# One attention kernel: the order of a reciprocal, of early statistics and of the mask's columns

## The chip, the core and the metric

The kernel runs on one core of a Trainium2 chip. Its time is the time on the device in microseconds. The core has five engines that run side by side and wait for each other by semaphores: TensorE (PE; its weight loads are shown as PEld), VectorE (DVE), ScalarE (ACT), GpSimd (POOL) and SyncE (SP), which here issues all DMAs in the order in which they are written.

## The reference, cut to what matters

Six blocks follow each other over 16 sequences of 1,024 tokens with 256 features. The first three make the input of the part that the change touches; it is the last three:

```python
x = x + 0.5 * _L1_ffn_ref(_layernorm(x, axis=-1), ...)      # "prep"
x = x + _L1_attn_ref(_layernorm(x, axis=-1), ...)           # attention
x = x + 0.5 * _L1_ffn_ref(_layernorm(x, axis=-1), ...)      # "post"

def _L1_attn_ref(x, Wq, Wk, Wv, Wo):                        # 16 heads of 16 features
    q, k, v = (proj(Wq), proj(Wk), proj(Wv))
    q = _apply_rope(q, cos, sin)
    k = _apply_rope(k, cos, sin)
    scores = jnp.einsum('bhqd,bhkd->bhqk', q, k) * scale
    scores = jnp.where(causal[None, None], scores, -jnp.inf)
    attn = jax.nn.softmax(scores, axis=-1)
    out = jnp.einsum('bhqk,bhkd->bhqd', attn, v)
    return jnp.einsum('bsd,ed->bse', out, Wo)
```

`_L1_ffn_ref` is a base matrix plus, for each token, two of eight low-rank products chosen by a gate.

## The kernel before

Three stages ran one after the other in the profiled execution: `mix_programs` (tiles `t_...`, to about 600 us), a short prologue, and `sequence_programs` (tiles `s_...`), which takes the rest. Other programs stand behind flags and did not run. In `sequence_programs` one iteration works on four sequences at once: the attention of sequence b, the blocks before attention of b + 1 ("prep": statistics, normalizing, routing, q and k with their rotation, V), those after attention of b - 1 ("post": output projection `wo`, statistics, routing, output), and the load and first statistics of b + 2 ("early"). Iterations for b = 1 to 13 are one loop, those at both ends are written out; TensorE's are all written out.

Attention goes in 48 steps, numbered s. A step is (head group hg of 4 heads, query chunk qc of 512, key block kb of 128): each head group has 4 steps for the first query chunk and 8 for the second, the last four of either being on the diagonal. 32 steps of 48 are on it. In a step TensorE makes the scores of 4 heads two steps ahead of their use (`score`), ScalarE exponentiates them in two halves (`exps`), and TensorE multiplies with V (`weigh_v`, which also adds up the denominators in an extra column). The scores' matmuls have 96 rows, and `quarters` (L173) cuts each into four, one for each 32 of the 128 columns of the array, that is for 32 keys; they stand side by side in the array. On a diagonal block, `off` columns of queries are left out, and a mask is added by four further matmuls (`mask` by the identity, 128 columns).

What else each engine does stands in tables by step: `PREP` for b + 1, `POST` for b - 1, `EARLY` for b + 2, `COPY_AT` for the copies of finished sums out of PSUM (n-th slot: hg, qc), `HALF` for the reciprocal and the scaling of the first two head groups, `LOAD_AT` for loads. Each engine's `iteration` goes through the steps and does its own share of each entry in a fixed order, so all engines are in-order queues:

- The denominators are moved by SP (`move_sums`) from the copied sums into `den`. VectorE's `invert` ("recip") waits for that. SP's `spread_recip` stores the reciprocal to DRAM, waits for the store, and loads it back spread over the partitions; VectorE's `scale` multiplies the sums with it into `attn`; the matmuls of "wo" wait for `attn`. Half 0 is done inside the iteration, half 1 in the next iteration, from `POST`.
- `rows(b, hg)` loads the q and k rows of a head group (seven DMAs, 1.5 MB). That of head group 1 stands at the end of SP's iteration before; its scores are due at step 12.
- "v" copies of VectorE bring V out of the bank `prep.bank`; the third is at step 46, the fourth at step 48 (`TAIL`). `weigh_v` of the next sequence's step 0 waits for the fourth.
- "stats" and "norm": VectorE makes mean and variance, POOL the reciprocal standard deviation, VectorE the normalized rows, and TensorE transposes them ("turn").

Of the kernel before, what the change touches and what calls it, by code (L numbers as in the profile page):

```python
# [43 lines left out]
P = 128  # L44
# [17 lines left out]
QC = 512  # L62
NQC = S // QC
KQ = QC // P
# [460 lines left out]
def moe_programs(m, io, const, stage, src, dst, done):  # L525
# [167 lines left out]
PREP = {  # L693
    0: [("stats", 1)], 1: [("turn", 0)], 2: [("turn", 1), ("norm", 1)], 4: [("turn", 2)], 5: [("turn", 3)],
    6: [("zg", 0)], 7: [("zg", 1), ("bias", 0)], 12: [("zg", 2)], 13: [("zg", 3)],
# [8 lines left out]
POST = {  # L704
    3: [("recip", 1)], 7: [("scale", 1)],
    8: [("wo", 0)], 9: [("wo", 1)], 10: [("wo", 2), ("stats", 0)], 11: [("wo", 3)], 12: [("stats", 1), ("norm", 0)],
# [13 lines left out]
HGSTEPS = STEPS // NHG  # L720
# [143 lines left out]
def sequence_programs(m, io, const, shifted, tallied=False, after=None):  # L864
# [113 lines left out]
    def sync(sp):  # L978
# [86 lines left out]
        def iteration(b, p, q, e):  # L1065
            for s in range(STEPS + 1):
# [8 lines left out]
                if e is not None and s in LOAD_AT:  # L1075
                    load(e, LOAD_AT[s])
                if b is not None and s in (HGSTEPS, 2 * HGSTEPS):
                    rows(b, s // HGSTEPS + 1)
# [10 lines left out]
                if q is not None:  # L1089
                    for kind, h in POST.get(s, ()):  # L1090
                        if kind in BANKED:
                            bank_b.next()
                        if kind == "store":
# [3 lines left out]
                            sp.dma_start(dram_at(x_out, q)[:, half, :], at(x, q % 3)[:, half, :]).then_inc(x_stored[h], 16)  # L1097
            if p is not None:
                rows(p, 1)

# [4 lines left out]
    def tensor(pe):  # L1105
# [68 lines left out]
        def score(b, s):  # L1174
            hg, qc, kb = SLOT_OF[s]
            off = max(kb - KQ * qc, 0) * P
            if hg == 0 and kb == 0:
                pe.wait_ge(first_loaded[qc], (b + 1) * per_rows)
            if s == 2 * HGSTEPS:
                pe.wait_ge(rows_loaded[0], (b + 1) * per_rows)  # L1180
            if hg % 2 and s % HGSTEPS == 0:
                pe.wait_ge(rows_loaded[1], (b * 2 + hg // 2 + 1) * per_rows)
            for p in range(2):

                pe.wait_ge(exped[p], b * STEPS + s + 1)
                for j in range(2):
                    h = 2 * p + j
                    last = quarters(pe, s_tile[p][:, j, off:QC], k_rows[:, hg % 2, h, kb * P:(kb + 1) * P],
                                    q_rows[:, hg % 2, h, qc * QC + off:(qc + 1) * QC], True, kb < KQ * qc)
                    if kb >= KQ * qc:  # L1190

                        last = quarters(pe, s_tile[p][:, j, off:off + P], mask[:], identb[:], False, True)
                last.then_inc(scored[p], 1)
# [113 lines left out]
    def gpsimd(pool):  # L1307
# [41 lines left out]
        def iteration(b, p, q, e):  # L1349
            for s in range(STEPS + 1):  # L1350
                if e is not None:
                    for kind, k in EARLY.get(s, ()):
                        side_item(prep, bank_a, kind, k, e)
                if p is not None:
                    for kind, k in PREP.get(s, ()):
                        side_item(prep, bank_a, kind, k, p)
                if q is not None:
                    for kind, k in POST.get(s, ()):
                        side_item(post, bank_b, kind, k, q)
                        if kind == "scale":  # L1360
                            check_range(q)

        pool.memset(identb[:], 0.0)
# [17 lines left out]
    def vector(dve):  # L1381
# [139 lines left out]
        def iteration(b, p, q, e):  # L1521
            for s in range(STEPS + 1):
                if b is not None and s in COPY_AT:
                    copy_sums(b, COPY_AT[s])
                if e is not None:
                    for kind, k in EARLY.get(s, ()):
                        side_item(prep, bank_a, kind, k, e)
                if p is not None:
# [9 lines left out]
                if b is not None and s in HALF:  # L1538
                    kind, c = HALF[s]
                    if kind == "recip":  # L1540
                        invert(b, c)
                    else:
                        scale(b, c)

        dve.wait_ge(weights, 16 * 10)
# [166 lines left out]
```

## Time and profile before

| | us |
|---|---|
| median of 3 runs | 3200.2 |
| lowest and highest | 3192.45, 3208.44 |
| the profiled execution | 3206.55 |
| its span, first to last instruction | 3204.7 |
| TensorE, matmuls | busy 2851.0 (89%) |
| VectorE | busy 1437.8 (45%) |
| ScalarE | busy 1588.7 (50%) |
| GpSimd | busy 944.1 (29%) |
| DMA queue of SP | 30.4% of 16 engines |

The profile is one execution, taken instruction by instruction. Busy time is the union of an engine's instructions. Matmuls are pipelined: their starts are recorded, their ends modelled, so that the distance from one start to the next says more than the duration. In the rows "idle before <-" names what ended an engine's wait. The granted clock of TensorE has two levels, 1.00 (2.4 GHz) and 0.50 (1.2 GHz); its mean over the run was 0.964.

### The profile page before, as it was taken

What the parts mean: (1) busy time and instruction counts of PE and PEld (TensorE: products, weight loads), DVE (VectorE), ACT (ScalarE), POOL (GpSimd) and SP (SyncE); (2) the same over time, 40 slices, a digit from 0 to 9 for tenths busy, and PEclk for the clock granted to TensorE, in tenths of its full rate; (3) what the DMA queues carried; (4) which work ended last, traced back from release to release, by engine and by line L of the source; (5) the groups of instructions that cost most, each with busy time, mean ns of one, the idle gap of its engine ahead of it and who ended that gap; (6) DMA issues with size and microseconds to landing.
All of it is one profiled execution on the core that took longest, in us unless ns stands there. A gap on an engine that the chain in (4) does not pass through costs nothing.

```text
span 3204.7 us, 111781 instructions
## 1 busy us (share of the span) xinstructions
PE 2851.0 (89%) x46420; PEld 1543.8 (48%) x46420; DVE 1437.8 (45%) x5208; ACT 1588.7 (50%) x2211; POOL 944.1 (29%) x721
## 2 busy tenths in 40 slices
PE   7999899458999999999999999999999999999874
PEld 4665556224354545444444545454545454545442
DVE  4666666432443535354444444444434353535222
ACT  2233232115756556556565655556565555655650
POOL 3434343221414132322323232324141413232200
PEclk9999999779999999999999999999999999999986
DMA  2121211213424242424243333424242424242420
GB/s 84 53 65 52 65 52 59 68 41 76 122 58 123 56 114 63 111 69 118 72 100 79 92 102 68 118 61 126 58 118 57 120 56 115 63 110 71 106 55 17
DMA packets 189969, 257.46 MB, mean 80 GB/s; under 512 B 20672, under 2 KB 167232, under 8 KB 180288
## 3 DMA queue, kind: packets, MB, share of 16 engines
q1 hardware_dynamic: 189504, 250.72, 30.4%
q8 instruction: 357, 5.85, 0.8%
q14 instruction: 108, 0.88, 0.1%
HBM read 156.27 MB, written 84.93 MB: 75 GB/s over the span
## 4 chain that ended last, share of the span: by engine, by line
issue 27%; PE 26%; DMA 7%; POOL 7%; SPq 4%; ACT 4%; DVE 4%; POOLq 1%; DVEq 0%; ACTq 0%
PE s_post_bank L177 9%; PE s_s_tile L177 7%; PE s_prep_bank L177 5%; PE s_o_bank L1209 5%; DMA recip<-s_recip 3%; DMA s_recip_rows<-recip 2%; ACT s_probs L1284 2%; POOL s_x L1322 2%; DMA s_den<-s_odd_num 2%; SPq L1000 2%; POOL s_turned_qk L1331 1%; POOL s_part L1341 1%; SPq L1049 1%; POOL s_prep_rstd L195 1%; ACT s_part L1275 1%
## 5 line engine op out<-in xcount | busy, mean ns | idle before, releaser
L1284 ACT ACTIVATE s_probs<-s_s_tile 128x1024 f32<-128x1024 f32 (+3 forms) x1536 | 1159.8, 812 | 826.0 <-PE s_s_tile L177 815.1
L177 PE MATMUL s_s_tile<-s_q_rows,s_k_rows 96*32 96x512 bf16 (+3 forms) x12288 | 765.5, 329 | 75.7 <-ACT s_probs L1284 71.3
L1209 PE MATMUL s_o_bank<-s_probs,s_v 128*32 128x512 f32 (+3 forms) x6144 | 635.4, 487 | 0.6 <-issue 0.4
L177 PEld LDWEIGHTS s_s_tile<-s_q_rows,s_k_rows 96*32 96x32 bf16 x12288 | 311.8, 96 | 411.2 <-ACT s_probs L1284 243.4
L177 PE MATMUL s_s_tile<-s_identb,s_mask 128*32 128x128 bf16 x8192 | 414.9, 221 | 0.2 <-issue 0.2
L388 ACT ACTIVATE t_silu<-t_psG,t_b_ig 128x512 f32<-128x512 f32 x128 | 88.0, 687 | 376.5 <-PE t_psG L319 376.5
L177 PE MATMUL s_prep_bank<-s_prep_xnT,s_w_qk 128*32 128x512 f32 x2048 | 249.9, 609 | 21.0 <-DVE s_rope L1479 20.2
L177 PEld LDWEIGHTS s_s_tile<-s_identb,s_mask 128*32 128x32 bf16 x8192 | 230.3, 98 | 42.0 <-issue 23.8
L346 PE MATMUL t_psY<-t_w_so,t_silu 128*128 128x256 f32 x1024 | 237.7, 392 | 0.0
L319 PE MATMUL t_psG<-t_xnT,t_w_ig 128*128 128x512 f32 x512 | 227.2, 597 | 0.8 <-ACT t_xnT L379 0.8
L1466 DVE TENSOR_TENSOR s_x<-s_post_bank,s_x 128x512 f32 (+1 forms) x128 | 88.6, 692 | 280.8 <-PE s_post_bank L177 280.7
L346 PEld LDWEIGHTS t_psY<-t_w_so,t_silu 128*128 128x128 f32 x1024 | 197.7, 195 | 31.2
L177 PE MATMUL s_post_bank<-s_w_o,s_attn 128*32 128x256 f32 x2048 | 145.5, 432 | 65.9 <-DVE s_attn L1519 63.0
L1322 POOL TENSOR_TENSOR s_x<-s_x,s_half_b 128x2048 f32 (+1 forms) x32 | 146.1, 4566 | 165.3 <-DVE s_post_xn L200 137.8
L1209 PEld LDWEIGHTS s_o_bank<-s_probs,s_v 128*32 128x32 f32 x6144 | 157.3, 110 | 76.8 <-issue 1.8
L1330 POOL TENSOR_TENSOR s_turned_qk<-s_rope 128x512 f32<-128x512 f32 x64 | 81.8, 1277 | 365.6 <-DVE s_rope L1479 365.4
L193 POOL TENSOR_TENSOR s_prep_var_eps<-s_prep_moments,c_eps 128x4 f32<-128x4 f32 x64 | 12.9, 202 | 563.0 <-DVE s_prep_moments L187 563.0
L1336 POOL TENSOR_TENSOR s_rest<-s_turned_qk,s_part 128x1024 f32<-128x1024 f32 x64 | 137.2, 2144 | 110.4 <-ACT s_part L1270 110.4
L1341 POOL TENSOR_TENSOR s_part<-s_rest,s_part 128x1024 bf16<-128x1024 f32 x64 | 137.4, 2147 | 91.3 <-ACT s_part L1275 88.4
L1466 DVE TENSOR_TENSOR s_x<-s_prep_bank,s_x 128x512 f32 (+1 forms) x64 | 44.3, 692 | 259.2 <-PE s_prep_bank L177 259.2
L319 PEld LDWEIGHTS t_psG<-t_xnT,t_w_ig 128*128 128x128 f32 x512 | 98.0, 192 | 111.3 <-issue 109.7
L177 PEld LDWEIGHTS s_prep_bank<-s_prep_xnT,s_w_qk 128*32 128x32 f32 x2048 | 60.4, 110 | 165.8 <-issue 110.6
(160 smaller groups left out, 3764.4 us busy)
## 6 DMA issues: line engine op xcount, KB each, us to landing
parts<-s_part SPq DMA_DIRECT2D x192, 256.0 KB, 2.3
s_q_rows<-parts SPq DMA_DIRECT2D x96, 256.0 KB, 4.7
s_q_rows<-parts SPq DMA_DIRECT2D x160, 128.0 KB, 3.0
s_k_rows<-parts SPq DMA_DIRECT2D x48, 384.0 KB, 7.0
t_x<-x SPq DMA_DIRECT2D x32, 512.0 KB, 4.4
x_mix<-t_x_out SPq DMA_DIRECT2D x32, 512.0 KB, 3.2
s_x<-x_mix SPq DMA_DIRECT2D x32, 512.0 KB, 4.6
s_recip_rows<-recip SPq DMA_DIRECT2D x64, 256.0 KB
```

Source lines behind the costliest of these rows:

```text
L177: last = pe.matmul(out[cols], weights[:, cols], moving, start=start, stop=stop, skip_group_check=True)
L319: last = pe.matmul(psG[f % 2][:], w_ig[:, c, f * P:(f + 1) * P], xnT[:, c, :], start=(c == 0), stop=(c == DC - 1))
L346: last = pe.matmul(psY[t // 2][:, t % 2, :], silu[:, f, t * P:(t + 1) * P], w_so[:, f, :], start=(f == 0), stop=(f == FC - 1))
L388: act.activation(silu[:, f, :], psG[f % 2][:], ACT.Silu, bias=b_ig[:, f:f + 1]).then_inc(gate_silu, 1)
L1000: sp.dma_start(buf[slot * HD:(slot + n) * HD, k, :, :].rearrange("r h t -> r (h t)"), dram_at(parts_r, b)[a, c * HD:(c + n) * HD, span]).t ...
L1209: last = pe.matmul(o_bank[n % 2][32 * h:32 * h + 32, off:QC], v[:, col:col + 32], probs[:, s % 2, h, off:QC], start=(kb == 0), stop=(kb >= ...
L1284: act.activation(probs[:, s % 2, 2 * p:2 * p + 2, off:QC], s_tile[p][:, :, off:QC], ACT.Exp, scale=float(HD) ** -0.5).then_inc(exped[p], 1)
L1322: pool.tensor_tensor(at(x, b % 3), at(x, b % 3), row_bcast(half_b[:], TS, [P, TS, D]), ALU.add).then_inc(side.biased, 1)
L1330: pool.tensor_tensor(turned_qk[:, 0, :], rope[:, 0, :], rope[:, 2, :], ALU.subtract)
L1336: pool.tensor_tensor(rest[:], turned_qk[:], part[0][:], ALU.subtract).then_inc(rest_ready, 1)
L1341: pool.tensor_tensor(part[2][:], rest[:], part[1][:], ALU.subtract).then_inc(part_ready[2], 1)
L1466: dve.tensor_tensor(tiles, side.bank[:].rearrange("p (t d) -> p t d", t=2), tiles, ALU.add)\
```

## The change

It has three parts, all within `sequence_programs`.

1. In `POST` the reciprocal of half 1 goes from step 3 to step 0, its scaling from step 7 to step 6. On SP the rows of head group 1 are loaded at step 0, after `spread_recip`, and no longer at the end of the iteration before. In `PREP`, `stats` 1 goes from step 0 to step 1, behind the reciprocal on VectorE.
2. `EARLY` items come last in a step on VectorE and POOL, in place of ahead of `PREP`. At step 46 `stats` 0 is thus behind the third V copy.
3. The mask of a diagonal block is written first, and only over the columns that a quarter masks (32, 64, 96 and 128 of them); the scores are added, without the columns that are masked in a whole quarter (0, 32, 64 and 96 of them).

```diff
 PREP = {
-    0: [("stats", 1)], 1: [("turn", 0)], 2: [("turn", 1), ("norm", 1)], ...
+    1: [("turn", 0), ("stats", 1)], 2: [("turn", 1), ("norm", 1)], ...
 POST = {
-    3: [("recip", 1)], 7: [("scale", 1)],
+    0: [("recip", 1)], 6: [("scale", 1)],
...
-                if b is not None and s in (HGSTEPS, 2 * HGSTEPS):
+                if b is not None and s in (0, HGSTEPS, 2 * HGSTEPS):
                     rows(b, s // HGSTEPS + 1)
...
-            if p is not None:
-                rows(p, 1)
...
-                    last = quarters(pe, s_tile[p][:, j, off:QC], k_rows[:, hg % 2, h, kb * P:(kb + 1) * P],
-                                    q_rows[:, hg % 2, h, qc * QC + off:(qc + 1) * QC], True, kb < KQ * qc)
-                    if kb >= KQ * qc:
-
-                        last = quarters(pe, s_tile[p][:, j, off:off + P], mask[:], identb[:], False, True)
+                    keys, queries = k_rows[:, hg % 2, h, kb * P:(kb + 1) * P], q_rows[:, hg % 2, h, :]
+                    if kb < KQ * qc:
+                        last = quarters(pe, s_tile[p][:, j, :], keys, queries[:, qc * QC:(qc + 1) * QC], True, True)
+                    else:
+
+                        for c in range(0, P, 32):
+                            pe.matmul(s_tile[p][c:c + 32, j, off:off + c + 32], mask[:, c:c + 32], identb[:, 0:c + 32],
+                                      start=True, stop=False, skip_group_check=True)
+                        for c in range(0, P, 32):
+                            last = pe.matmul(s_tile[p][c:c + 32, j, off + c:QC], keys[:, c:c + 32],
+                                             queries[:, qc * QC + off + c:(qc + 1) * QC],
+                                             start=False, stop=True, skip_group_check=True)
...
             for s in range(STEPS + 1):
-                if e is not None:
-                    for kind, k in EARLY.get(s, ()):
-                        side_item(prep, bank_a, kind, k, e)
                 if p is not None:
...
+                if e is not None:
+                    for kind, k in EARLY.get(s, ()):
+                        side_item(prep, bank_a, kind, k, e)
```

SP's queue at the turn from one iteration to the next, before (`s_k_rows` and `s_q_rows` by L1000 are the rows of head group 1, L1055 the reciprocal's stores, L1062 its spread):

```order
L1044 DMA s_den<-s_odd_num 16x1x128
L1049 DMA s_num<-s_odd_num 16x512 x4
L1000 DMA s_q_rows<-parts 16x4096 x2
L1000 DMA s_q_rows<-parts 32x4096 x2
L1000 DMA s_k_rows<-parts 48x4096
L1000 DMA s_k_rows<-parts 32x4096
L1000 DMA s_k_rows<-parts 16x4096
L1055 DMA recip<-s_recip 8x4x128 x2
L1062 DMA s_recip_rows<-recip 128x1x512 x2
L1042 DMA s_den<-s_num 16x1x128 x2
```

The same place after:

```order
L1044 DMA s_den<-s_odd_num 16x1x128
L1049 DMA s_num<-s_odd_num 16x512 x4
L1055 DMA recip<-s_recip 8x4x128 x2
L1062 DMA s_recip_rows<-recip 128x1x512 x2
L1000 DMA s_q_rows<-parts 16x4096 x2
L1000 DMA s_q_rows<-parts 32x4096 x2
L1000 DMA s_k_rows<-parts 48x4096
L1000 DMA s_k_rows<-parts 32x4096
L1000 DMA s_k_rows<-parts 16x4096
L1042 DMA s_den<-s_num 16x1x128 x2
```

The seven row loads moved behind the reciprocal's stores and its spread, and stay ahead of the next denominators' move.

VectorE's queue from step 46 to the end of the turn, before (`s_v` are the V copies, `s_odd_num` the copy of the last sums):

```order
L187 BN_AGGR s_prep_moments<-s_prep_stats 128x2 x4
L1482 REGISTER_ALU
L1486 REGISTER_ALU
L1488 COPY s_v<-s_prep_bank 128x16x16 x2
L1398 ISA
L200 TENSOR_SCALAR s_prep_xn<-s_x,s_prep_moments,s_prep_rstd 128x256 x4
L1495 REGISTER_ALU
L1503 COPY s_odd_num<-s_o_bank 128x512
L1482 REGISTER_ALU
L1488 COPY s_v<-s_prep_bank 128x16x16 x2
```

The same place after:

```order
L1493 COPY s_v<-s_prep_bank 128x16x16 x2
L1397 ISA
L184 ISA
L184 BN_STATS s_prep_stats<-s_x 128x6
...
L187 BN_AGGR s_prep_moments<-s_prep_stats 128x2 x4
L1403 ISA
L200 TENSOR_SCALAR s_prep_xn<-s_x,s_prep_moments,s_prep_rstd 128x256 x4
L1500 REGISTER_ALU
L1508 COPY s_odd_num<-s_o_bank 128x512
L1487 REGISTER_ALU
L1493 COPY s_v<-s_prep_bank 128x16x16 x2
```

The statistics moved behind the third V copy; the normalizing, the copy of the last sums and the fourth V copy follow as before.

TensorE's queue at one masked head, before (`s_identb,s_mask` is the mask, the other the scores):

```order
L177 MATMUL s_s_tile<-s_q_rows,s_k_rows 32x512 x4
L177 MATMUL s_s_tile<-s_identb,s_mask 32x128 x4
```

The same head after:

```order
L1192 MATMUL s_s_tile<-s_identb,s_mask 32x32
L1192 MATMUL s_s_tile<-s_identb,s_mask 32x64
L1192 MATMUL s_s_tile<-s_identb,s_mask 32x96
L1192 MATMUL s_s_tile<-s_identb,s_mask 32x128
L1195 MATMUL s_s_tile<-s_q_rows,s_k_rows 32x512
L1195 MATMUL s_s_tile<-s_q_rows,s_k_rows 32x480
L1195 MATMUL s_s_tile<-s_q_rows,s_k_rows 32x448
L1195 MATMUL s_s_tile<-s_q_rows,s_k_rows 32x416
```

The mask moved ahead of the scores, and both have fewer columns; the number of matmuls is the same.

## Rows read from the trace of the kernel before

**Rows 1.** Page, part 1: busy us, share of the span, instructions of each engine.
```profile
PE 2851.0 (89%) x46420; PEld 1543.8 (48%) x46420; DVE 1437.8 (45%) x5208; ACT 1588.7 (50%) x2211; POOL 944.1 (29%) x721
```

**Rows 2.** By stretch: us, PE, PEld, DVE, ACT, POOL busy, PEclk, DMA share, GB/s.
```profile
892.50:895.50 3.00, 3.00 (x37) 1.84 (x32) 0.00 (x0) 0.00 (x0) 0.00 (x0) 0.50 0.02 5
2561.60:2568.30 6.70, 5.84 (x72) 3.44 (x76) 1.41 (x2) 1.18 (x2) 0.00 (x0) 0.50 0.01 2
2111.00:2250.00 139.00, 132.98 (x2584) 68.70 (x2576) 63.25 (x235) 85.02 (x116) 44.59 (x32) 1.00 0.38 95
```

**Rows 3.** Waits of the whole run: us in total, times, longest us.
```profile
PE s_s_tile L177 <- ACT s_probs L1284: 71.3, 185, 0.6
PE s_post_bank L177 <- DVE s_attn L1519: 63.0, 16, 14.0
```

**Rows 4.** Chain of waits, 1920 to 1952 us: start, us, what.
```profile
1926.29 3.92 DMA s_den<-s_odd_num
...
1932.92 0.35 SPq L1000
...
1939.36 4.89 DMA recip<-s_recip
...
1944.92 4.71 DMA s_recip_rows<-recip
```

**Rows 5.** Timeline of TensorE at the first `wo`: start, us, engine, line, operation.
```profile
1946.91 1.03 PE L1209 MATMUL s_o_bank<-s_probs,s_v 128*32 128x512 f32 x8
1951.14 3.30 PE L177 MATMUL s_post_bank<-s_w_o,s_attn 128*32 128x256 f32 x32 [3.19 <-DVE s_attn L1519]
...
1955.58 1.91 PE L177 MATMUL s_post_bank<-s_w_o,s_attn 128*32 128x256 f32 x32
```

**Rows 6.** Chain of waits after the last sequence, 3104 to 3125 us.
```profile
3105.50 1.73 DMA s_den<-s_odd_num
3107.25 0.52 SPq L1049
...
3109.71 0.71 SPq L1055
...
3117.37 1.24 DVE s_attn L1519
```

**Rows 7.** Timeline of TensorE: masked heads with 512 and with 128 columns.
```profile
1960.17 0.40 PE L177 MATMUL s_s_tile<-s_q_rows,s_k_rows 96*32 96x512 bf16 x4
1960.39 0.24 PE L177 MATMUL s_s_tile<-s_identb,s_mask 128*32 128x128 bf16 x4
1960.45 0.40 PE L177 MATMUL s_s_tile<-s_q_rows,s_k_rows 96*32 96x512 bf16 x4
...
2005.28 0.24 PE L177 MATMUL s_s_tile<-s_q_rows,s_k_rows 96*32 96x128 bf16 x4
2005.33 0.24 PE L177 MATMUL s_s_tile<-s_identb,s_mask 128*32 128x128 bf16 x4
2005.39 0.24 PE L177 MATMUL s_s_tile<-s_q_rows,s_k_rows 96*32 96x128 bf16 x4
```

**Rows 8.** Timelines of VectorE, then TensorE, at the turn between two sequences.
```profile
1920.94 1.41 DVE L184 BATCH_NORM_STATS2 s_prep_stats<-s_x 128x6 f32 x4 [0.34 <-issue]
...
1922.87 0.76 DVE L1488 COPY s_v<-s_prep_bank 128x256 f32<-128x256 f32 x2
1924.28 1.38 DVE L200 TENSOR_SCALAR s_prep_xn<-s_x,s_prep_moments,s_prep_rstd 128x256 f32 x4 [0.65 <-POOL s_prep_rstd L195]
...
1926.18 0.75 DVE L1488 COPY s_v<-s_prep_bank 128x256 f32<-128x256 f32 x2
...
1920.81 1.90 PE L177 MATMUL s_prep_bank<-s_w_v,s_prep_xnT 128*32 128x256 f32 x32
...
1928.72 1.03 PE L1209 MATMUL s_o_bank<-s_probs,s_v 128*32 128x512 f32 x8
...
1937.31 0.66 PE L1124 MATMUL s_prep_bank<-c_ident,s_prep_xn 128*128 128x128 f32 x4
```

More of the change, by code:

```diff
@@ L693 @@
 PREP = {
-    0: [("stats", 1)], 1: [("turn", 0)], 2: [("turn", 1), ("norm", 1)], 4: [("turn", 2)], 5: [("turn", 3)],
+    1: [("turn", 0), ("stats", 1)], 2: [("turn", 1), ("norm", 1)], 4: [("turn", 2)], 5: [("turn", 3)],
     6: [("zg", 0)], 7: [("zg", 1), ("bias", 0)], 12: [("zg", 2)], 13: [("zg", 3)],
@@ L1524, in iteration @@
                     copy_sums(b, COPY_AT[s])
-                if e is not None:
-                    for kind, k in EARLY.get(s, ()):
-                        side_item(prep, bank_a, kind, k, e)
                 if p is not None:
@@ L1543, in iteration @@
                         scale(b, c)
+                if e is not None:
+                    for kind, k in EARLY.get(s, ()):
+                        side_item(prep, bank_a, kind, k, e)
         dve.wait_ge(weights, 16 * 10)
```

## Prediction

> **What bounds the kernel now.** I read the views in this order: the engines' shares on the page, the busy time by stretch, the waits, the chain of waits over one turn from one sequence to the next, and then the timelines of TensorE and VectorE at the places the diff names. In the page [rows 1] the reader is to see one engine well above the rest: TensorE busy 89%, ScalarE 50%, VectorE 45%. The stretch from 2111 to 2250 us, most of one iteration of the sequence loop, says it more sharply: TensorE is busy 132.98 of 139 us at clock 1.00 [rows 2]. So inside an iteration the time is the columns that TensorE streams, and what leaves its queue leaves the kernel. An iteration has one real hole, just before that stretch. TensorE waited 63.0 us in 16 waits for `attn` from VectorE, the longest 14.0 [rows 3]. One wait belongs to each sequence; the 14.0 is the last, where nothing else is left to do, so the other 15 are 49.0 us, 3.27 each.
>
> The chain [rows 4] shows what each of the 15 is made of. The denominators' move lands 3.92 us after it was issued; SP moves sums; from 1932.92 SP issues the seven row loads of head group 1; only at 1939.36 does it issue the second store of the reciprocal, which takes 4.89 us to land behind the rows' 1.5 MB; the spread takes 4.71 us more; VectorE scales, and TensorE's first `wo` starts at 1951.14 [rows 5]. Its last work before that (the `o_bank` group at 1946.91, whose successors start 0.86 us after such a group) ended at 1947.77. So the hole is 3.37 us against the 3.19 us that the row gives, since the record of a matmul ends some 0.18 us after its columns are through. The mean hole is thus 3.27 + 0.18 = 3.45 us. A second price follows it: that `wo` group takes 3.30 us where the next takes 1.91 [rows 5], and the granted clock there is 0.50, 1.2 GHz in place of 2.4 [rows 2].
>
> **Part 1: reciprocal at step 0, ahead of the rows.** Removed from the chain: the row loads' issue and most of the reciprocal's queueing. What the new chain takes is shown by the last sequence, which has no row loads [rows 6]: denominators' move 1.73 us; four moves of sums 2.46 us (3107.25 to 3109.71); stores, spread and their landings 7.66 us, to 3117.37. From the denominators' move to `scale` that is 11.87 us. That move was issued at 1926.29 and will be 2.66 us later (part 2), so `scale` can start near 1940.8. The first `wo` is wanted near 1948.4 (1947.77, plus 0.95 of part 2, less some 0.3 of part 3), and `scale` takes 1.24 us. The reciprocal has 6 us to spare; the wait goes whole, and what is next late at `wo` is nothing that I find. Worth: 15 x 3.45 = 52 us. With the hole its clock loss goes: 3.30 - 1.91 = 1.39 us where the clock is lost; two more such falls, one of them twice as long, are in [rows 2]. Not every wait need have one, since some are shorter than others; for 12 of 15 it is 17 us, and I take 16. The last wait, 14.0 us, stays. **Gain 68 us, between 52 (no clock) and 75 (15 falls, a few of them long).**
>
> Every queue that it is moved past: on SP the row loads now come after the spread. They start at about 1937, when the spread is issued (its landing less 4 us), are issued in the 6 us of now and land 5 us later, by the spacing of [rows 4]: about 1948. They are wanted at step 12's scores, two `wo` groups and two steps behind 1948.4, past 1953. On VectorE the reciprocal (0.95 us) waits for the denominators at step 0, ahead of `stats` 1, `norm` 1 and the copy of slot 0. `norm` 1 has TensorE waiting behind it: the transposes of step 4, at 1937.31 now [rows 8] and at about 1938.0 then. The move is issued at 1928.9; landed in 1.73 us it gives reciprocal 1930.7 to 1931.6, statistics and `norm` 1 (3.34 us from start to start, [rows 8]) at 1935.0 to 1936.4: 1.6 us to spare. With the 3.92 us of [rows 4] it ends at 1938.6 and costs 0.6 us an iteration, 9 us in all. I take the first, as the load that was ahead of it (`x`) has then landed: 0. POOL only swaps its two small `seen` additions with the addition of the bias, at nothing.
>
> **Part 2: early statistics behind the V copies.** Work is neither added nor removed; the question is who stood waiting. Now `stats` 0 runs at 1920.94, and the third V copy at 1922.87, hardly later than its matmuls are done (started at 1920.81, record of 1.90 us) [rows 8]: it lost nothing by standing behind the statistics. POOL makes the standard deviation during that copy and `norm` 0 starts at 1924.28. In the new order `stats` 0 starts after the copy, at 1923.6; from its start to `norm` 0 takes 3.34 us; so `norm` 0 starts at 1926.94, 2.66 us later, and behind it on VectorE stand the copy of the last sums and the fourth V copy. That one ends at 1926.93 now and at 1929.6 then, and TensorE's first weighted sum of the next sequence, which may not start before V is complete, stands at 1928.72. It becomes 1929.67: **a loss of 0.95 us on each of 15 turns, 14 us**. Bounds: 0 (if ScalarE's exponentials are as late) and 20.
>
> **Part 3: the trimmed mask.** Before, each masked head is a group of four score matmuls (one per column quarter, side by side) and a group of four mask matmuls of 128 columns. The rows give the rate: with 512 columns the mask group starts 0.22 us after the scores and the next scores 0.06 later, 0.28 a head; with 128 columns it is 0.05 + 0.06 = 0.11 to 0.12 [rows 7]. That is columns at 2.4 GHz (640 in 0.267, 256 in 0.107) plus 0.005 to 0.01 for two changes of group. After, every quarter streams 32 + N columns instead of 128 + N: the mask's 32, 64, 96, 128 are followed by N, N - 32, N - 64, N - 96 scores. If the quarters run independently, a head loses 96 columns, 0.040 us. There are 8,192 mask matmuls, so 2,048 heads: 82 us. The two ends are 0 (a group waits for its longest quarter: 128 + N again) and 82. That quarters advance each for itself is made likely by [rows 7]: a following group starts when the first quarter's columns are through, not the last one's. Loads of weights bind no earlier, since at present one is hidden behind 53 ns of columns.
>
> Not all of it shortens the path. TensorE waited for the exponentials at the head of 185 score groups out of 768 steps [rows 3]; there a quicker group only waits longer. The same goes for the two masked steps at the turn of part 2, where VectorE's V copy decides. 185 in 768 is a quarter, and I cut that: **gain 61 us, between 0 and 82.**
>
> The Trainium skill speaks against it. TensorEngine Tiling (Array Packing), section Instruction Overhead, gives each matmul an overhead of some 60 cycles and advises against narrowing what is already narrow: the 32-column mask would cost as 60, a head would win 28 ns, all heads 57 us in place of 82. TensorE: Matmul & The Clock Gate has a floor of about 25 ns from start to start; taken for all eight matmuls of a head this is 200 ns, which [rows 7], with eight in 0.11 to 0.12 us, already contradicts.
>
> **Sum.** 68 - 14 + 61 = 115 us off the profiled execution's 3206.55, that is 3091.5. That execution lies 6.4 us above the median of the three runs, 3200.2, from which the same sum gives **3085 us**.
>
> **Rivals.**
> - The trimmed quarters do not pack; a group lasts as long as its longest. For it: no row shows neighbours of unequal length. Against: the staggered starts. 3200.2 - 68 + 14 = 3146 us. Chance 0.12.
> - The new hole at the turn costs the clock. TensorE stands still there in pieces already, at no cost in clock; 0.95 us more is added, and the hole of 3.4 us before `wo` did cost it. A loss of 1.39 us 15 times gives 3085 + 21 = 3106; with the late `norm` 1 of part 1 it is 3115. Chance 0.13.
> - The change does not do what it says: `scale` is again late, because den and reciprocal stores meet other traffic; the hole and the clock stay. 3085 + 68 = 3153. The chain would have to be 6 us longer than in [rows 6]. Chance 0.03.
> - All goes through: no loss at the turn, no cut in part 3. 3200.2 - 75 - 82 = 3043; with half of each about 3060. Chance 0.08.
> - The other side: the short masks leave the scores' weights uncovered. A quarter can load its scores' weights only when its mask has started; today 53 ns of columns cover that, then 13 ns. If a load needs more than 0.040 us beyond today's 58 ns from group to group, that is 98 ns, heads get 0.040 us slower instead of quicker: 3085 + 61 + 82 = 3228 us. The kernel is slower than before once a head costs over (68 - 14)/2048 = 0.026 us more than now. Against it: today's masks start their successors after 58 ns, so a load needs at most that. Chance 0.04.
>
> **How the numbers follow.** The forecast as summed, within 3060 to 3105, has 0.60, the rivals 0.40. The range 3050 to 3148 leaves out the slow rival, the failed part 1 and the extreme of the good one, under 2 in 10 with the tails. A measurement of this kernel tells about 0.5% from no change, 16 us. Only the slow rival ends above 3216: slower 0.05, with a little for what I do not see. Between 3184 and 3216 two of the losses must come together: 0.05. Faster 0.90.
>
> **What would show it.** In the changed kernel's profile: the wait of `post_bank` for `attn` down from 63 to about 14 us, in one piece; SP's second reciprocal store some 5 us after the last denominators' move, not 13; no 0.5 clock after the turn; masked heads of 512 columns from start to start in 0.24 us and those of 128 in 0.07 to 0.08; the fourth V copy 2.7 us after its present place against the third, and the first weighted sum right behind it. It is wrong if heads keep 0.28 us (part 3), if the transposes of step 4 wait for `norm` 1 (part 1), or if the first weighted sum does not move against the third V copy (part 2).

## The result, and the profile after

The changed kernel takes **3163.1 us** (median of 4 runs, 3160.9 to 3168.3) against 3204.3 for the kernel before on the same chip: a ratio of 0.988, 95% interval 0.984 to 0.991. It is 41 us faster. The forecast was 115 us, and 3163.1 lies above the range of 3050 to 3148. The profiled execution took 3161.1 us with a span of 3159.3.

TensorE lost 56 us of busy time against [rows 1], 2794.9 for 2851.0 (page, part 1), and the span 45:

```profile
PE 2794.9 (88%) x46420; PEld 1557.4 (49%) x46420; DVE 1442.5 (46%) x5208; ACT 1586.8 (50%) x2211; POOL 942.9 (30%) x721
```

**The wait for `attn`** is gone but for its last piece. In the waits of the whole run (total us, times, longest us), the first line answers to the second of [rows 3]:

```profile
PE s_post_bank L177 <- DVE s_attn L1524: 13.9, 1, 13.9
PE s_o_bank L1214 <- DVE s_v L1493: 17.7, 15, 1.3
PEld s_s_tile L1192 <- issue: 49.2, 166, 3.3
PEld s_s_tile L1195 <- issue: 32.9, 74, 4.8
```

The other three lines are what came. The second is the price of part 2, predicted. The last two are "issue", time in which TensorE waited for nothing that the profile shows, at the diagonal scores (mask L1192, scores L1195). Before, all scores and masks had one line, with no piece over 1.9 us; now single ones last 4.8:

```profile
PEld s_s_tile L177 <- issue: 84.7, 356, 1.9
```

**Where such a piece stands.** Timeline of TensorE, step 7 of the first iteration of the loop:

```profile
887.13 0.23 PE L1192 MATMUL s_s_tile<-s_identb,s_mask 128*32 128x64 bf16 x4
887.19 0.32 PE L1195 MATMUL s_s_tile<-s_q_rows,s_k_rows 96*32 96x384 bf16 x1
892.07 0.32 PE L1195 MATMUL s_s_tile<-s_q_rows,s_k_rows 96*32 96x352 bf16 x3 [4.56 <-issue]
...
894.27 0.85 PE L177 MATMUL s_post_bank<-s_w_o,s_attn 128*32 128x256 f32 x3
```

TensorE stops in the middle of a head, between one column quarter and the next, which stand next to each other in its program with no wait between. And what SP does just before, in its timeline:

```profile
874.86 1.43 SPq L1055 DMA_DIRECT2D recip<-s_recip  x2
877.44 1.26 SPq L1062 DMA_DIRECT2D s_recip_rows<-recip  x2
879.00 1.79 SPq L1000 DMA_DIRECT2D s_q_rows<-parts  x4
880.97 1.25 SPq L1000 DMA_DIRECT2D s_k_rows<-parts  x3
```

The reciprocal is stored and spread early, as planned, and from 879.0 the seven row loads of head group 1 follow at once. Last, the DMA queues in two windows, 880.5 to 889.3 us and 889.3 to 890.7 us (packets, MB, share of 16 engines):

```profile
DMA packets 352, 1.54 MB, mean 175 GB/s; under 512 B 83, under 2 KB 83, under 8 KB 191
...
q1 hardware_dynamic: 352, 1.54, 102.6%
```
```profile
q1 hardware_dynamic: 42, 0.18, 60.1%
q8 instruction: 1, 0.02, 5.8%
```

In the first window the rows fill all 16 DMA engines, and not one packet of instructions is moved. Queue 8 is TensorE's: 357 packets of 16,384 B in the run are 5.85 MB, 63 B for each of its 92,840 instructions (that the queue is TensorE's is read from this match), for its program is written out and streams past it. Its last packet before was at 872.6; the next begins at 889.33 and takes 1.30 us, and TensorE goes on 1.44 us after that packet's end. In steps 6 to 11 TensorE stood still 13 times for over 0.6 us, 27.4 us together, and **all 13 holes end 1.25 to 1.49 us after the end of an instruction packet**. In the trace of before there is none in these steps. The clock pays as well: the granted clock is at half speed five times in steps 7 to 9, three times for 3.41 us and twice for 6.83.

**Why here and not before.** The bytes are the same in both kernels, and the rows of head groups 2 and 3 (from steps 12 and 26 on) are as many; behind those the changed kernel has no hole over 0.6 us in the loop. What is new is the place. Before, the rows of head group 1 began to move at step 2 or 3 of the loop's iterations and had landed in step 6 or 7. Steps 2 to 5 start only 50 to 58 matmuls and weight loads each, 22 to 29 a us; in steps 6 to 13 it is some 145, about 50 a us where TensorE doesn't wait. Now the rows begin in step 3 or 4 and land in steps 7 to 9, so the stretch without a packet ends among the dense steps. The longest distance from one packet's start to the next there was 8.5 to 12.5 us before and is 9.2 to 16.7 now. This is read from the traces; that the place matters, e2 and e7 below bear out.

**The turn.** Timeline of VectorE, then TensorE, as in [rows 8]:

```profile
2060.62 0.76 DVE L1493 COPY s_v<-s_prep_bank 128x256 f32<-128x256 f32 x2 [2.15 <-PE s_prep_bank L177]
2061.72 1.41 DVE L184 BATCH_NORM_STATS2 s_prep_stats<-s_x 128x6 f32 x4 [0.34 <-issue]
...
2065.05 1.38 DVE L200 TENSOR_SCALAR s_prep_xn<-s_x,s_prep_moments,s_prep_rstd 128x256 f32 x4 [1.48 <-POOL s_prep_rstd L195]
...
2066.95 0.75 DVE L1493 COPY s_v<-s_prep_bank 128x256 f32<-128x256 f32 x2
```
```profile
2067.76 1.06 PE L1214 MATMUL s_o_bank<-s_probs,s_v 128*32 128x512 f32 x8 [1.26 <-DVE s_v L1493]
```

From the third V copy's start to the fourth's end are now 7.08 us (2060.62 to 2067.70), before 4.06; that is 3.0 us more, for 2.7 predicted. TensorE waits 1.26. In seven iterations of the loop the granted clock then falls, at the end of step 47 or in step 0. By stretch, columns as in [rows 2], two such falls:

```profile
1319.00:1322.40 3.40, 2.89 (x44) 1.53 (x48) 1.66 (x4) 0.50 (x2) 0.00 (x0) 0.51 0.08 19
1612.60:1619.40 6.80, 5.91 (x88) 2.96 (x92) 3.57 (x12) 2.25 (x5) 0.20 (x1) 0.50 0.30 89
```

**The masks.** Three heads of 512 columns, to set beside [rows 7]:

```profile
1903.52 0.23 PE L1192 MATMUL s_s_tile<-s_identb,s_mask 128*32 128x32 bf16 x4
1903.54 0.38 PE L1195 MATMUL s_s_tile<-s_q_rows,s_k_rows 96*32 96x512 bf16 x4
1903.76 0.23 PE L1192 MATMUL s_s_tile<-s_identb,s_mask 128*32 128x64 bf16 x4
```

A head goes from start to start in 0.24 us instead of 0.28.

**By step.** From the start of each step's first `o_bank` matmul in the two traces, 15 iterations together: steps 7 and 8 are 39.1 us shorter, the turn (step 47) is 17.0 longer, steps 0 and 1 are 8.7 longer, and the other 43 steps are 29.5 shorter. A diagonal head's saving of 0.04 us, 0.16 a step, stands whole in steps 6, 11, 12, 18, 23, 30, 31, 36, 42 and 44, and hardly or not at all in 10, 13, 22, 24, 32, 37, 43 and 45; step 34 is 3.5 us longer; steps 14 and 38, which have no diagonal scores, have become longer.

### The profile page after: what moved, and what is told of

It reads as the page before. It is cut to its first block, busy times and chain, and to the rows that moved or that the text cites. A ratio compares the mean times of both kernels' runs of the same rounds, so it can differ in the third digit from the quotient of the medians.

```text
span 3159.3 us, 111768 instructions
## 1 busy us (share of the span) xinstructions
PE 2794.9 (88%) x46420; PEld 1557.4 (49%) x46420; DVE 1442.5 (46%) x5208; ACT 1586.8 (50%) x2211; POOL 942.9 (30%) x721
## 3 DMA queue, kind: packets, MB, share of 16 engines
q8 instruction: 357, 5.85, 0.8%
## 4 chain that ended last, share of the span: by engine, by line
issue 31%; PE 31%; POOL 7%; ACT 5%; DVE 4%; POOLq 1%; DMA 1%; SPq 0%; DVEq 0%; ACTq 0%
PE s_post_bank L177 8%; PE s_o_bank L1214 7%; PE s_prep_bank L177 5%; ACT s_probs L1289 3%; PE s_s_tile L177 3%; PE s_s_tile L1195 3%; POOL s_x L1327 2%; PE s_s_tile L1192 1%; POOL s_turned_qk L1336 1%; POOL s_part L1346 1%; POOL s_prep_rstd L195 1%; PE s_prep_bank L1122 1%; ACT s_part L1280 1%; POOL s_turned_qk L1335 1%; DVE s_prep_zg L1463 1%
## 5 line engine op out<-in xcount | busy, mean ns | idle before, releaser
L1214 PE MATMUL s_o_bank<-s_probs,s_v 128*32 128x512 f32 (+3 forms) x6144 | 659.2, 496 | 20.2 <-DVE s_v L1493 17.7
L1195 PE MATMUL s_s_tile<-s_q_rows,s_k_rows 96*32 96x256 bf16 (+14 forms) x8192 | 432.8, 282 | 8.8 <-issue 8.8
L1192 PE MATMUL s_s_tile<-s_identb,s_mask 128*32 128x32 bf16 (+3 forms) x8192 | 378.6, 202 | 44.4 <-ACT s_probs L1289 31.2
L177 PE MATMUL s_s_tile<-s_q_rows,s_k_rows 96*32 96x512 bf16 x4096 | 284.5, 383 | 51.7 <-ACT s_probs L1289 51.0
L1192 PEld LDWEIGHTS s_s_tile<-s_identb,s_mask 128*32 128x32 bf16 x8192 | 242.9, 97 | 169.5 <-ACT s_probs L1289 107.5
L1195 PEld LDWEIGHTS s_s_tile<-s_q_rows,s_k_rows 96*32 96x32 bf16 x8192 | 234.6, 98 | 81.7 <-issue 32.9
L1214 PEld LDWEIGHTS s_o_bank<-s_probs,s_v 128*32 128x32 f32 x6144 | 190.6, 111 | 84.8 <-DVE s_v L1493 21.5
L177 PEld LDWEIGHTS s_s_tile<-s_q_rows,s_k_rows 96*32 96x32 bf16 x4096 | 84.7, 95 | 204.6 <-ACT s_probs L1289 145.8
L177 PE MATMUL s_post_bank<-s_w_o,s_attn 128*32 128x256 f32 x2048 | 134.6, 398 | 24.5 <-DVE s_attn L1524 13.9
```

Source lines behind the costliest of these rows:

```text
L177: last = pe.matmul(out[cols], weights[:, cols], moving, start=start, stop=stop, skip_group_check=True)
L1192: pe.matmul(s_tile[p][c:c + 32, j, off:off + c + 32], mask[:, c:c + 32], identb[:, 0:c + 32], start=True, stop=False, skip_group_check=True)
L1195: last = pe.matmul(s_tile[p][c:c + 32, j, off + c:QC], keys[:, c:c + 32], queries[:, qc * QC + off + c:(qc + 1) * QC], start=False, stop=T ...
L1214: last = pe.matmul(o_bank[n % 2][32 * h:32 * h + 32, off:QC], v[:, col:col + 32], probs[:, s % 2, h, off:QC], start=(kb == 0), stop=(kb >= ...
```

## The experiments

Each ratio is to the kernel before on the same chip, with its 95% interval; times are medians of 4 or 5 runs. The experiments ran at other times and on several chips, on which the kernel before took 3192.7 to 3201.0 us, against 3204.3 beside the changed kernel. So a difference between runs of different groups is given twice, by the ratios (taken of 3200 us) and by the medians; e1 to e4, e5 to e7, e8 to e10 and e11 with e12 are one group each.

### e1 and e2: one part alone

e1 is the kernel before with

```diff
 PREP = {
-    0: [("stats", 1)], 1: [("turn", 0)], ...
+    1: [("turn", 0), ("stats", 1)], ...
...
 POST = {
-    3: [("recip", 1)], 7: [("scale", 1)],
+    0: [("recip", 1)], 6: [("scale", 1)],
...
-                if b is not None and s in (HGSTEPS, 2 * HGSTEPS):
+                if b is not None and s in (0, HGSTEPS, 2 * HGSTEPS):
...
-            if p is not None:
-                rows(p, 1)
```

and e2 is the kernel before with the new `score` only.

> The kernel before with the first part of the change alone: reciprocal of the second half at step 0 and ahead of the rows of head group 1, scaling at step 6; V copies and mask as before. Theory A (TensorE now waits in steps 7 to 9 for its own instructions, whose 16 KB blocks are read over the same DMA engines as the rows): the wait of the first wo for attn goes (71.3 us of waits before), the stalls marked issue of some 25 to 35 us stand at steps 7 to 9 here too, and the time is 3204 - 40 = about 3164 us. Rival B (those stalls come from the shorter masks, whose small matmuls leave TensorE's queue too short): they are gone here and the time is 3204 - 68 = about 3136 us.

> The kernel before with the trimmed mask alone. From the comparison of the traces by step, masked heads save 0.16 us a step in 12 to 16 of the 24 steps that have one, 2 to 2.5 us an iteration: 3204 - 35 = about 3169 us. If the saving were as the prediction summed it (61 us), 3143 us; if what was gained in a step is given back at the wait for attn in step 8, which is still there, about 3175 us.

**Measured:** e1 3173.2 us, 0.9928 (0.990 to 0.995); e2 3171.4 us, 0.9932 (0.991 to 0.996); before 3194.5. Part 1 alone brings some 21 to 23 us, not 68, and less than the 40 that I expected. Rival B falls: with full masks the holes are there too, 14 of them and 31.7 us together in steps 6 to 11, and by step, 7 to 9 are together only 28.5 us shorter. The short masks don't cause them. In e1's waits:

```profile
PE s_s_tile L177 <- issue: 17.9, 9, 4.0
```

(The "71.3 us of waits before" in the expectation is the line for `s_probs`; the wait for `attn` was 63.0.) The mask alone brings 22 to 23 us where 35 were expected; the diagonal steps are 32 of 48, not the 24 of its expectation. Part of what it saves up to step 7 is given back in the wait for `attn`, which has grown from 63.0 to 67.9 us. With the trimmed mask and the rows in their old place e2 has two holes in steps 6 to 11, 0.8 us each.

### e3: the early statistics ahead of the V copies again

```diff
             for s in range(STEPS + 1):
+                if e is not None:
+                    for kind, k in EARLY.get(s, ()):
+                        side_item(prep, bank_a, kind, k, e)
                 if p is not None:
                     for kind, k in PREP.get(s, ()):
...
-                if e is not None:
-                    for kind, k in EARLY.get(s, ()):
-                        side_item(prep, bank_a, kind, k, e)
```

> The changed kernel with the second part undone: the early statistics stand ahead of the V copies on VectorE and GpSimd again. The comparison of the traces by step puts 17 us on the turn (1.3 us, 13 times) and 9 us on the two steps behind it, in which the granted clock was at half more often. If both belong to this part: 3163 - 26 = about 3137 us. If only the wait does and the clock falls there for another reason: about 3146 us. If the hole at the turn merely moves to the next step: 3163 us.

**Measured:** 3141.8 us, 0.983 (0.981 to 0.985), faster than the changed kernel by 15 us (ratios) or 21 (medians). Both the wait and the clock belong to this part: the waits for `s_v` at L1214 are gone, and no fall of the clock stands in steps 47, 0 or 1 of the loop any more. In the traces steps 47, 0 and 1 are 32.2 us shorter than in the changed kernel. Part of it is lost again behind them: e3 has 14 holes in steps 6 to 11, 38.7 us together, against 13 and 27.4.

### e4: the rows of head group 1 with an eighth of their bytes

```diff
+                    if hg == 1 and not isinstance(b, int):
+                        part_of = slice(hg * HG * S, hg * HG * S + S // 2)
+                        sp.dma_start(buf[slot * HD:(slot + n) * HD, k, 0, 0:S // 2],
+                                     dram_at(parts_r, b)[a, c * HD:(c + n) * HD, part_of]).then_inc(rows_loaded[k], 16)
+                        continue
```

> The changed kernel, but inside the loop the rows of head group 1 load an eighth of their bytes (one head of four and half its tokens) in as many transfers with the same waits; the scores of that head group are computed from rows of an earlier load, so the values are others. Theory A (instruction blocks come late because the rows' transfer fills the DMA engines at that time): the waits of TensorE marked issue in steps 7 to 9 fall from some 80 us in the waits view to under 20, and the time is 3163 - 30 = about 3133 us. Rival B (shorter masks or TensorE's own issue rate cause them): the waits stay and the time is within 5 us of 3163.

**Measured:** 3125.0 us, 0.978 (0.976 to 0.980): **32 us (ratios) or 38 (medians) faster than the changed kernel**, with TensorE's, VectorE's and all other work untouched. In the waits the scores' line has lost its long pieces (to be held against L1195 <- issue 32.9, 74, 4.8):

```profile
PEld s_s_tile L1200 <- issue: 23.9, 70, 0.7
```

In total these lines and the mask's fell from 82.1 only to 65.0 us; most of it is small change that stands in every kernel. By step, over 15 iterations, 7 to 9 are 36.9 us shorter than in the changed kernel. Of that 24.2 are holes (25.0 against 0.8 in these iterations); the other 12.7 are not taken apart, but the changed kernel's clock is at half speed there for 20.5 us and e4's never. Two holes are left in all of e4's steps 6 to 11, 3.2 us together, and both stand in the two last sequences, which are outside the loop and load their rows whole. Steps 7 and 8 are 74.8 shorter than before, of which some 5 are the mask's, by the 0.16 us a step.

### e5, e6 and e7: the same bytes, queued otherwise

```diff
+PACE = (4, 4, 5, 6, 7, 8, 9)
...
-                if b is not None and s in (0, HGSTEPS, 2 * HGSTEPS):
+                if b is not None and s in (HGSTEPS, 2 * HGSTEPS):
...
+        def row_part(b, n):
+            sp.wait_ge(used, b * STEPS + PACE[n] + 2)
+            a, (slot, c, m) = [(a, run) for a in range(2) for run in RUNS[a]][n]
+            buf = (q_rows, k_rows)[a]
+            sp.dma_start(buf[slot * HD:(slot + m) * HD, 1, :, :].rearrange("r h t -> r (h t)"),
+                         dram_at(parts_r, b)[a, c * HD:(c + m) * HD, HG * S:2 * HG * S]).then_inc(rows_loaded[1], 16)
...
+                for n, step in enumerate(PACE):
+                    if step == s:
+                        row_part(b, n)
```

e5 has this on top of e3, e6 on top of the changed kernel. e7 is e5 with `PACE = (7,) * 7`.

> e3 (reciprocal early, mask trimmed, V copies first), with the seven transfers of the rows of head group 1 issued one a step over steps 4 to 9 instead of in one go behind the spread; the same bytes. Theory A (instruction blocks come late behind the 1.5 MB that stand in the DMA queues at once): steps 7 and 8 lose their stalls as in e4 and the time is e3 - 38 = 3142 - 38 = about 3104 us; if a transfer of 256 to 384 KB is by itself long enough to hold a block back, half of it, about 3122 us. Rival C (what counts are the bytes moved in those steps, however they are queued): 3142 us.

> The changed kernel itself with the paced rows of e5. If the three effects add up: 3163 - 38 = about 3125 us, the time of e4 with all its bytes moved, and 21 us above e5 (the price of the early statistics, e3 against the changed kernel). If the clock that TensorE loses behind the turn and the stalls of steps 7 to 9 were two faces of one thing, less than 10 us above e5.

> e3 with all seven transfers issued at once, but at step 7 instead of about step 5. Theory A: the stalls marked issue move with the transfer, out of steps 7 and 8 and into steps 9 to 11; the total changes little, 3142 +- 15 us, unless the scores of step 12, computed in step 10, have to wait for the rows, which the waits view would show as a wait for a DMA. Rival B (steps 7 to 9 are too dense in small matmuls for TensorE's queue, whatever the DMA does): they stay in steps 7 and 8.

**Measured:** e5 **3097.3 us, 0.970 (0.968 to 0.972)**, 95 us below before, and below the changed kernel by 57 us (ratios) or 66 (medians); e6 3118.7 us, 0.977 (0.975 to 0.979); e7 3111.2 us, 0.976 (0.974 to 0.977).

e5 and e6 bear out theory A: all bytes are moved, but no longer queued at once. Rival C falls. In e5 two holes over 0.6 us are left in steps 6 to 11, 4.3 us together, against e3's 14 of 38.7. e6 has one, of 0.8 us, and its steps 7 to 9 are 37.0 us shorter than the changed kernel's, as e4's are; the whole is 34 us (ratios) or 44 (medians) faster. e6 against e5, on one chip, is the price of the early statistics: 21.3 us.

e7 was half a hit. The holes move with the transfer, out of steps 7 and 8 and into 9 and 10. SP's timeline, TensorE's, and the DMA queues from 1612 to 1621.4 us:

```profile
1611.97 1.76 SPq L1011 DMA_DIRECT2D s_q_rows<-parts  x4
1613.92 1.25 SPq L1011 DMA_DIRECT2D s_k_rows<-parts  x3
```
```profile
1619.91 1.93 PE L177 MATMUL s_post_bank<-s_w_o,s_attn 128*32 128x256 f32 x32
...
1624.62 0.23 PE L1207 MATMUL s_s_tile<-s_identb,s_mask 128*32 128x96 bf16 x2 [2.78 <-issue]
```
```profile
q1 hardware_dynamic: 291, 1.57, 89.9%
```

Again no instruction packet begins in those 9.4 us; the next one starts at 1621.49, takes 1.63 us, and TensorE goes on 1.50 after its end. But these holes are 8 and their sum is 15.1 us, against 38.7 in e3 (a ninth, of 3.1 us in sequence 0, is a wait for the rows themselves), and the kernel is 24 us (ratios) or 31 (medians) faster than e3 where I had expected nothing. It isn't that the steps behind need fewer instructions: 9 to 11 start some 145 each, as 6 to 8 do. What the traces show is a shorter stretch: the rows land 10.7 to 11.4 us after their first issue, in e3 12.2 to 16.3, and the longest distance from one packet's start to the next there is 8.6 us on average, against 13.2. Why they land sooner from step 7 on, no run tells.

### e8 to e12: what the trimmed mask is worth

e8 is e5 with the old mask. e9 (trimmed) and e10 (old mask) relieve ScalarE:

```diff
-                act.activation(probs[:, s % 2, 2 * p:2 * p + 2, off:QC], s_tile[p][:, :, off:QC], ACT.Exp,
+                low = (off + QC) // 2 if hg else off
+                act.activation(probs[:, s % 2, 2 * p:2 * p + 2, low:QC], s_tile[p][:, :, low:QC], ACT.Exp,
```

e11 (trimmed) and e12 (old mask) also halve, inside the loop, the columns of side work on GpSimd, ScalarE and VectorE (not ScalarE's copies for the blocks after attention), all in the manner of

```diff
-                pool.tensor_tensor(rest[:], turned_qk[:], part[0][:], ALU.subtract).then_inc(rest_ready, 1)
+                w = slice(0, QC if isinstance(b, int) else QC // 2)
+                pool.tensor_tensor(rest[:, :, w], turned_qk[:, :, w], part[0][:, :, w], ALU.subtract).then_inc(rest_ready, 1)
```

> e5 with the mask as before (512 columns for every quarter): what the trimmed mask is worth when the wait for attn and the stalls of steps 7 to 9 are both out of the way. The prediction took 61 us, 4 heads a step in 24 steps of 16 iterations at 0.04 us. If the 0.16 us a step come through only in the 12 to 16 steps where the comparison of the traces shows them, 3097 + 35 = about 3132 us; if all of it, 3158 us; if the short masks cost as much as they save, 3097 us.

> e5 with ScalarE relieved: from head group 1 on its exponentials take only the second half of the columns of each score tile (the weights of the first half are those of an earlier slot, so the values are others). TensorE's work is the same. Measured for itself it tells how much of a step ScalarE sets: the waits for s_probs (82 us on TensorE in e5) should fall to under 20 us, and the time to between 3020 and 3080 us. Its purpose is the pair with e10.

> e8 with the same relief of ScalarE as in e9. If the trimmed mask loses part of its worth because TensorE next waits for the exponentials (theory), the pair e10 minus e9 is near the whole sum, 55 to 61 us, against some 35 for e8 minus e5. If the saving is lost elsewhere (copies of the side chain, TensorE's own order), e10 minus e9 is again some 35 us.

> e9 with the other engines relieved as well, inside the loop: the subtractions of GpSimd and the copies of ScalarE that split Q and K in three parts, the copies of the transposed rows (head's side only), VectorE's rotation and its additions into x all take half their columns (the other halves keep older data, so the values are others). TensorE's work is that of e5. Purpose: the pair with e12. For itself between 2980 and 3040 us.

> e11 with the mask as before. e9 and e10 were 33 us apart where the full sum is 58 to 61, with ScalarE's exponentials halved, so ScalarE alone doesn't take the rest. If the rest is lost wherever TensorE's next wait is for some other engine (the zT copy behind GpSimd in step 34, VectorE's addition that frees the bank in step 10), e12 minus e11 is 48 to 61 us. If the trimmed form itself costs something on TensorE that the sum left out, it stays at 30 to 36 us.

**Measured:**

| pair | old mask | trimmed | difference |
|---|---|---|---|
| e8, e5 | 3132.4 us, 0.980 (0.977 to 0.982) | 3097.3 us, 0.970 | 31 by the ratios, 35 by the medians |
| e10, e9 | 3078.1 us, 0.962 (0.960 to 0.964) | 3045.2 us, 0.952 (0.949 to 0.955) | 33 |
| e12, e11 | 3058.7 us, 0.956 (0.954 to 0.958) | 3006.4 us, 0.940 (0.938 to 0.942) | 52 |

("24 steps" in the expectation of e8 is the prediction's quarter taken off the 32 diagonal steps.) e8 is also the kernel before with part 1 alone and paced rows. It is 63 us (medians) or 65 (ratios) faster than before, and in the traces step 8 alone is 65.6 us shorter: that is what part 1 is worth when instructions come in time. Against e1, which queues the rows at once, e8 is 41 to 42 us faster, with the old mask in both.

The trimmed mask is worth 31 to 35 us with the wait for `attn` and the holes out of the way. My theory that the exponentials take the rest fell with e10 minus e9. By step, 24, 32, 43 and 45 now did get shorter (7.7 us together, where they are 2.2 longer from e8 to e5), but steps 18 and 47 lost their savings in turn, and TensorE's waits for `s_probs` stood at 35 us, not under 20. With the other engines relieved too the pair is 52 us apart: what came back is what TensorE's next wait, for another engine than ScalarE's exponentials, had taken. Some 30 of the 82 us are still missing then; no run takes them apart. Step 34 shows the loss best. TensorE there, in e8 and then in e5:

```profile
2141.06 1.89 PE L177 MATMUL s_prep_bank<-s_prep_xnT,s_w_qk 128*32 128x512 f32 x16
2143.33 0.66 PE L1151 MATMUL s_post_bank<-c_ident,s_post_zg 128*128 128x128 f32 x4 [0.38 <-ACT s_post_zT L1273]
```
```profile
2117.05 1.92 PE L177 MATMUL s_prep_bank<-s_prep_xnT,s_w_qk 128*32 128x512 f32 x16
...
2119.84 0.66 PE L1151 MATMUL s_post_bank<-c_ident,s_post_zg 128*128 128x128 f32 x4 [0.87 <-ACT s_post_zT L1280]
```

From the first group to the second are 2.27 us in e8 and 2.79 in e5: the wait for the copy of `zT` has grown from 0.38 to 0.87 us. Step 34 becomes 0.22 us longer and takes back half of the 0.42 that steps 30 to 33 had saved. That copy stands on ScalarE behind one of `turned_qk`, which GpSimd makes in a subtraction and an addition of 1.27 us each; the chain has its own length, however fast TensorE gets there. The pairs bear it out: over 15 iterations the trimmed mask makes step 34 longer by 3.3 us from e8 to e5 and by 4.5 from e10 to e9, but shorter by 1.1 from e12 to e11, where the work of that chain ahead of the copy is halved.

## Why the prediction was wrong, point by point

**Part 1, predicted +68 us.** Right in mechanism, and near in size: `scale` is done 0.8 to 7.7 us before it is needed (2.0 or more but once), the wait is down to the 13.9 us of the last sequence, the clock's fall with it (13 falls in step 8 before, three of them twice as long as the others), and e8 measures 63 to 65 us. The step that failed is the clause "what is next late at `wo` is nothing that I find". What was next late was TensorE's program. I had the rows' new place, from about 1937 to about 1948, and asked only who waits for the rows. I did not ask who else uses the DMA engines. On the page before, the instruction queue is one line:

```profile
q8 instruction: 357, 5.85, 0.8%
```

The reader is to see not the 0.8% but that it is on the same 16 engines as the rows. Nor did I ask how many instructions TensorE starts a us where the rows went: before, they moved mostly through steps 2 to 5, at half the rate of steps 6 to 8. With the bytes taken away or paced, 32 to 38 us (e4) or 34 to 44 (e6) come back, 37 of them in steps 7 to 9 of either trace; this is the largest part of the miss.

The Trainium skill describes this fetch in Runtime: NRT & Kernel Launch, section Instruction fetch mechanics: blocks of 16 KiB over a DMA queue of the engine's own, ahead of use, at a cost that is "mostly hidden". The packets of 16,384 B agree. "Hidden" holds here wherever the rows move through sparse steps, and even behind the 1.5 MB of head groups 2 and 3; in steps 7 to 9 a late block cost up to 4.56 us.

**Part 2, predicted -14 us; e6 against e5 shows -21.** The order of events was right to the step. Two sizes were off. The wait is 1.26 us and the step 1.3 longer in the loop, where I had 0.95: I let the statistics start where the copy ends, though [rows 8] gives them 0.34 us of issue of their own, and 0.95 + 0.34 is 1.29. And the clock, which I had put aside as rival 2, did fall, in seven iterations of the loop; steps 0 and 1 are 8.7 us longer. That rival priced a fall at 1.39 us, 15 times; it came at half the turns (nine in e4, twelve in e6). The loss at the turn itself is larger than 21, 32.2 us in steps 47, 0 and 1 of the traces of e3 and the changed kernel, and part of it comes back in the steps behind.

**Part 3, predicted +61 us; 31 to 35.** The quarters advance each for itself, heads take 0.24 us, and neither the rival on packing nor the one on weight loads came about. What failed is the cut of a quarter, 82 to 61, which counted only waits for the exponentials at the head of a score group. Even as a count of those it was off: the 185 waits of [rows 3] stand in 117 of the 768 steps, and only 35 of these steps write diagonal scores. A saving of 0.16 us is lost where a later wait for any engine takes it up, of which [rows 3] shows one kind. The right cut was 0.6, not a quarter: 82 to 33. That the forecast had a cut at all, and of the right sign, doesn't make its reason right.

**Sum.** By the ratios, along the chain before, e8, e5, e6, changed kernel: 65 (part 1, paced) + 31 (mask) - 23 (early statistics) - 34 (rows at once) = 39 us, and the changed kernel's own ratio is 39, its medians 41. The chain ends at that number by construction; what it tells is the shares. The forecast had 68 + 61 - 14 and nothing for the last. The range missed because every case in it was a gain or loss inside one of the three parts; none was about what the parts share with the rest of the program.

**Of the signs named to look for,** the wait for `attn`, SP's stores (issued from 2072.38, 5.3 us behind the denominators' move at 2067.07), the heads and the V copies behaved as said; "no 0.5 clock after the turn" did not come. That so many came true and the time did not is itself the lesson: they tested each part, not what was left uncovered.

## What to carry to other kernels

When a wait on the critical engine goes away, look at what else was late behind it, and count the engine's own instructions among the things that have to arrive: a long written-out program is a DMA stream. Don't queue a megabyte in one go so that it moves during a stretch that is dense in small matmuls; the same bytes at one transfer a step brought 34 to 44 us here. And a saving of a tenth of a microsecond a step is worth only the share of steps that no other engine ends; find that share from all waits of the bounding engine, not from the longest line.

## What the runs showed of the hardware

- TensorE's instructions come in packets of 16,384 B that take 1.15 us on average. In two stretches in which another queue kept the 16 DMA engines busy (102.6% of their time for 8.8 us, 89.9% for 9.4 us), none was moved. It is no rule for every such stretch: in other iterations of e7 single packets begin 2.2 to 5.4 us after the rows' first issue, and there no hole follows.
- From the end of such a packet to the first instruction after a hole pass 1.25 to 1.49 us; this holds for all 13 holes of the changed kernel and, from 1.23 to 1.54 us, for the 8 of e7 and the 2 of e5.
- The same 1.5 MB cost TensorE no hole over 0.6 us in the loop where it moved behind steps 2 (in e2 two of 0.8), 12 or 26, and 13 of 0.7 to 4.6 us where it moved up to steps 7 to 9 (about 50 matmuls and loads started a us).
- TensorE can stop between two column quarters of one head: at 887.2 us one quarter's scores were issued, and the other three 4.9 us later.
